# New instruction orders from the third normalisation to the loop, and a loop whose second bank goes by ScalarE and Pool

### Which function is being tuned?

```python
# block 2 (cut to what matters)
n = layernorm(x)                         # the third normalisation
q = softmax(Wq n + bq, over 16 dims)     # 8 heads of 16; per image and point
k = softmax(Wk n + bk, over the points); v = Wv n + bv
x = x + Wo (q (k^T v)) + bo              # linear attention
n = layernorm(x)                         # the fourth normalisation
r = softmax(mean over images of Wr n + br)   # weights of 8 experts
for e in range(8):                       # the loop at the end
    h = relu(bn1(W1[e] n)); z = relu(bn2(W2[e] h))
    x = x + r[e] * (Wo[e] z + bo[e])
```

### What was edited?

Nothing is computed otherwise. The part behind the first block's loop is cut into small functions, which each engine then calls in a new order; the parts of the program before that keep theirs.

- PE: the spread of the middle weights (L760 before) goes ahead of the third normalisation; the router's bias product behind it; keys and values come before the second pair of queries; the two `mixes` stand apart; in the fourth normalisation the last variance gets a bank of its own (7). The two `keep_clock` products ahead of the loop are gone, and the first middle product stands in their place.
- Loop: `UPS_AHEAD` is 3 instead of 5. Steps 0 and 1 are written out ahead of it. The bank of the second half is copied by ScalarE into `HALF` (`f_half_out`) and added to `X` by Pool; VectorE adds the first bank only, but both for the last group. The last middle product goes into two free banks of the up products and stands one step ahead.
- VectorE, ScalarE and Pool: other orders of the same instructions; each of the four weight copies is waited for where it is first used.

```diff
-UPS_AHEAD = 5
+UPS_AHEAD = 3
+        HALF = REL[:, N:]
...
         def var_bank(n, q):
-            return 3 if n == 3 else 2 + q % 2
+            return (3, 3, 3, 7)[q] if n == 3 else 2 + q % 2
...
+        FB_COUNT = (2, 3, 4, 5)
+        def middle_tile(t):
+            return PS[:, Z1_BANK[t % 2]] if t // 2 == STEPS - 1 else tile_of(t, Z2_BANK)
...
             def f_mid(s):
                 pe.wait_ge(h1_ready, 2 * s + 2)
-                if s:
+                if s == 0:
+                    pe.wait_ge(ln_taken, 4 * NQ - 1)
+                    pe.wait_ge(xc_copied, 4 * NQ)
+                    pe.wait_ge(w2s_ready, HALVES)
+                elif s < STEPS - 1:
                     pe.wait_ge(hw_ready, 2 * s - 1)
+                if s == 1:
+                    pe.wait_ge(fb_out, 1)
...
             def f_down(s):
-                if p == 0 and u:
-                    pe.wait_ge(x4_ready, 2 * u)
+                if s == 0:
+                    pe.wait_ge(fw_dve, 2)
+                    pe.wait_ge(fw_act, 2)
+                elif p == 0:
+                    pe.wait_ge(x4_ready, 2 * u - 1)
+                    pe.wait_ge(fw_act, 2 + u)
                 pe.wait_ge(hw_ready, 2 * s + 2)
...
-            for s in range(STEPS):
+            f_up(3)
+            f_weights_spread(2)
+            f_weights_spread(3)
+            f_mid(1)
+            f_up(4)
+            f_mid(2)
+            f_down(0)
+            f_down(1)
+            for s in range(2, STEPS):
                 if s + UPS_AHEAD < STEPS:
                     f_up(s + UPS_AHEAD)
-                if s + 1 < STEPS:
+                if s < STEPS - 2:
                     f_mid(s + 1)
+                if s == STEPS - 3:
+                    f_mid(STEPS - 1)
                 f_down(s)
...
+            def f_half_out(u):                                    # ScalarE
+                act.wait_ge(wo_done, PAIRS * (u + 1))
+                act.activation(HALF[:, cols(u)], PS[:, Y2_BANK[1]], ACT.Copy).then_inc(fw_act, 1)
...
+            for s in range(5, STEPS):
+                if s >= 7 and s % PAIRS == 3:
+                    f_half_out(s // PAIRS - 1)
+                f_h1(s)
...
             def f_add(u):                                         # VectorE
                 dve.wait_ge(wo_done, PAIRS * (u + 1))
                 dve.wait_ge(bias_added, 2 * u + 2)
-                dve.tensor_tensor(X[:, cols(u)], PS[:, Y2_BANK[0]], X[:, cols(u)], ALU.add).then_inc(x4_ready, 1)
-                dve.wait_ge(x4_ready, 2 * u + 1)
-                dve.tensor_tensor(X[:, cols(u)], PS[:, Y2_BANK[1]], X[:, cols(u)], ALU.add).then_inc(x4_ready, 1)
+                if u:
+                    dve.wait_ge(x4_ready, 2 * u)
+                dve.tensor_tensor(X[:, cols(u)], PS[:, Y2_BANK[0]], X[:, cols(u)], ALU.add).then_inc(x4_ready, 1)
...
+            for u in range(NQ - 1):                               # Pool
+                pool.wait_ge(fw_act, 3 + u)
+                pool.wait_ge(x4_ready, 2 * u + 1)
+                pool.tensor_tensor(X[:, cols(u)], X[:, cols(u)], HALF[:, cols(u)], ALU.add).then_inc(x4_ready, 1)
```

More of the change, by code:

```diff
@@ new lines, in _ @@
+            router_bias()
+            queries(0)
+            keys(0)
+            keys(1)
+            keys(2)
+            values(0)
+            keys(3)
+            values(1)
+            queries(1)
+            values_turn()
+            keys_turn(0)
+            keys_turn(1)
+            queries(2)
+            contexts()
+            queries_back(0)
+            heads()
+            queries_back(1)
+            mixes(0)
+            queries_back(2)
+            queries(3)
+            mixes(1)
@@ new lines, in _ @@
+            queries_back(3)
+            queries_back(4)
+            attend(0)
+            attend(1)
+            queries_back(5)
+            center3(0)
+            attend(2)
+            center3(1)
+            ln_pe_var(pe, 3, 0)
+            queries_back(6)
+            queries_back(7)
+            ln_pe_var(pe, 3, 1)
+            attend(3)
+            center3(2)
+            center3(3)
+            f_up(0)
+            ln_pe_var(pe, 3, 2)
+            ln_pe_var(pe, 3, 3)
+            f_route(0)
```

596 lines of the change are left out of this document (338 added, 258 removed).

### Where does the old version spend its time?

The page is one execution under the profiler, slowest core; times in us unless marked ns, Lnnn a source line. Parts: engine busy times, 40 slices in busy tenths (PEclk is TensorE's granted clock), DMA queues, the critical chain, the costliest instruction groups (busy, mean ns, idle before and its releaser), DMA issues.

```text
span 207.5 us, 3486 instructions
## 1 busy us (share of the span) xinstructions
PE 181.6 (87%) x1265; PEld 76.4 (37%) x1265; DVE 141.2 (68%) x311; ACT 110.7 (53%) x183; POOL 75.5 (36%) x105
## 2 busy tenths in 40 slices
PE   6986679869999899999999889799889999999880
PEld 4324632234254222222245568352233454332220
DVE  2468888769658848888976885856356257574852
ACT  2198848404787966453027676736675555555000
POOL 8480097620870130414553297673304500000000
PEclk9999655587999999999999996999999999999999
DMA  5629338000000000000000000000000000202022
GB/s 163 173 54 134 52 108 329 0 0 3 0 0 5 0 3 0 0 0 3 0 0 5 0 0 3 0 0 3 2 0 0 3 0 5 49 0 52 0 54 51
DMA packets 5761, 6.50 MB, mean 31 GB/s; under 512 B 2008, under 2 KB 5368, under 8 KB 5616
## 3 DMA queue, kind: packets, MB, share of 16 engines
q1 hardware_dynamic: 5024, 5.62, 10.5%
q10 hardware_dynamic: 720, 0.66, 1.4%
HBM read 4.01 MB, written 1.05 MB: 24 GB/s over the span
## 4 chain that ended last, share of the span: by engine, by line
PE 58%; DVE 20%; ACT 8%; issue 6%; POOL 4%; DMA 2%; DVEq 0%; SPq 0%; ACTq 0%
PE ps L722 7%; PE ps L382 6%; PE ps L893 5%; PE ps L673 5%; PE ps L940 5%; PE ps L927 5%; PE ps L589 3%; PE ps L367 3%; PE ps L570 2%; ACT hidden_of_all_tokens L392 2%; DVE hidden_of_all_tokens L1296 2%; ACT hidden_of_all_tokens L1103 2%; PE ps L853 2%; PE ps L692 2%; DMA x_resid<-in_x 2%
## 5 line engine op out<-in xcount | busy, mean ns | idle before, releaser
L1705 DVE SCALAR_TENSOR_TENSOR gated_x<-ps,bn_shift_negated,hidden_of_all_tokens 128x512 f32<-128x512 f32 x32 | 22.5, 745 | 16.2 <-PE ps L930 16.0
L1201 ACT ACTIVATE hidden_of_all_tokens<-ps,bn_shift,bn_scale 128x512 f32<-128x512 f32 x32 | 23.1, 773 | 14.0 <-PE ps L893 14.0
L1103 ACT ACTIVATE hidden_of_all_tokens<-ps,weights 128x512 f32<-128x512 f32 x32 | 19.9, 685 | 9.1 <-PE ps L673 8.9
L1557 DVE TENSOR_TENSOR hidden_of_all_tokens<-hidden_of_all_tokens,ps 128x512 f32<-128x512 f32 x32 | 20.5, 682 | 5.8 <-PE ps L692 5.7
L386 POOL TENSOR_TENSOR hidden_of_all_tokens<-hidden_of_all_tokens 128x512 f32<-128x512 f32 x16 | 18.1, 1149 | 15.9 <-DVE hidden_of_all_tokens L404 12.1
L392 ACT ACTIVATE hidden_of_all_tokens<-ps,weights 128x512 f32<-128x512 f32 x16 | 10.9, 683 | 23.8 <-PE ps L382 23.1
L411 DVE TENSOR_TENSOR x_normed<-hidden_of_all_tokens 128x512 f32<-128x512 f32 x16 | 12.5, 782 | 12.6 <-ACT hidden_of_all_tokens L394 12.4
L893 PE MATMUL ps<-x_normed,weights 64*64 64x512 f32 x128 | 20.8, 598 | 0.3 <-ACT hidden_of_all_tokens L1201 0.2
L382 PE MATMUL ps<-hidden_of_all_tokens,weights 128*128 128x512 f32 x32 | 16.9, 624 | 2.3 <-POOL hidden_of_all_tokens L386 1.3
L940 PE MATMUL ps<-gated_x,weights 64*64 64x512 f32 x32 | 16.5, 595 | 2.0 <-DVE x_resid L1713 1.4
L673 PE MATMUL ps<-x_normed,weights 64*64 64x512 f32 x128 | 17.4, 612 | 1.0 <-ACT hidden_of_all_tokens L1103 1.0
(11 more groups left out here) (289 smaller groups left out, 383.9 us busy)
## 6 DMA issues: line engine op xcount, KB each, us to landing
weights<-in_weights SPq DMA_DIRECT2D x1, 2087.5 KB, 8.1
out_x<-x_resid SPq DMA_DIRECT2D x8, 128.0 KB, 2.4
hidden_of_all_tokens<-hidden_of_all_tokens SPq DMA_DIRECT2D x7, 128.0 KB, 3.7
x_resid<-in_x ACTq DMA_DIRECT2D x4, 128.0 KB, 3.5
x_resid<-in_x SPq DMA_DIRECT2D x4, 128.0 KB, 3.7
weights<-in_weights SPq DMA_DIRECT2D x1, 419.0 KB, 6.1
taps_shifted<-taps_padded SPq DMA_DIRECT2D x9, 18.1 KB
weights<-in_weights SPq DMA_DIRECT2D x1, 130.0 KB, 2.3
```

The lines of the kernel that those rows point to most:

```text
L1103: act.activation(HID[:, cols(t)], tile_of(t, Z_BANK), ACT.Gelu, bias=w("b1", cols=slice(p, p + 1))).then_inc(gelu_done, 1)
L1201: act.activation(h1_tile(t), tile_of(t, Z1_BANK), ACT.Relu, bias=bn_c[:, p:p + 1], scale=bn_a[:, p:p + 1]).then_inc(h1_ready, 1)
L1557: dve.tensor_tensor(HID[:, cols(t)], HID[:, cols(t)], cb, ALU.mult).then_inc(hs_ready, 1)
L1705: dve.scalar_tensor_tensor(HW[:, t % PAIRS].rearrange("p (b n) -> p b n", n=N), tile_of(t, Z2_BANK).rearrange("p (b n) -> p b n", n=N), ne ...
```

### How fast was the old version?

| | us |
|---|---|
| median of 3 runs | 209.35 |
| lowest and highest | 208.19, 209.94 |
| the profiled execution | 209.46 |
| its span, first to last instruction | 207.5 |
| mean granted clock of TensorE | 0.932 of full |

### What was expected?

Pool was taken to pace the attention, a serial chain the fourth normalisation, PE the loop. Gains 1.8 + 1.05 + 2.64 + 1.06 + 1.69 = 8.24 us from 209.46 gave 201.2 us, 1.5 either way; the range was 199.3 to 205.2 us.

### Did it help?

The edit saved 3.5% of the run time.

The changed kernel takes **201.56 us**, the median of four runs (201.1 to 203.15); the kernel before took 209.64 in the same series. The ratio is 0.9648, 95% interval 0.9579 to 0.9718, so the gain is 7.4 us, between 5.9 and 8.8. The forecast was 201.2 us. In a second series on another chip the change took 203.78 us and the ratio was 0.9679 (0.961 to 0.9748), a gain of 6.8 us. The other runs left no trace.

What follows compares the result with a forecast made beforehand.

Steps and rivals of the forecast that it cites:

- Third normalisation: PE's order ahead of the attention: no gain counted, with one product of 0.86 us either way as bound.
- Attention: Pool's query passes: idle falls from 5.7 to 3.5 us, so the last pass ends 1.8 us earlier.
- the second maximum: VectorE in the attention: taken before the keys' scaling, it starts Pool's second pass at about 117.75 instead of 119.42.
- the dip: Half clock at 124.90 in the attention; the better case without it: 1.55 us less, 199.7 us, chance 0.05.
- the old lengths: Attention: the new lists were followed with instruction lengths from the old order, giving Pool idle of 3.5 us.
- Fourth normalisation: From Pool's last query product to the last scaled group: earlier logarithm and own variance bank, together 1.05 us.
- the early logarithm: Fourth normalisation: first group's logarithm between the last two query copies cuts a loss of about 1.0 us to 0.3.
- Start of the loop: From the weights' parts to steady work: first scaled product needs only its own weight copy; gain 2.64 us.
- the second rival: Low clock at the loop's start: one dip costs 1.55 us more, 202.8 us, chance 0.11.
- No clock cost without fillers: Loop's start: up 2 and middle 0 replace the fillers, full clock stays, nothing counted.
- New groups: Loop at the second and third group: first down product no longer waits, 2 x 0.53 = 1.06 us.
- the end: Last hidden tiles to last addition: 8.65 us against 13.78 with four products more (3.44 us), gain 1.69 us.

Runs made afterwards that it cites:

- the second traces: Repeat profiles of both kernels without edits: the changed kernel again, ratio 0.9679 to the kernel before; the kernel before again, ratio 0.9996.
- the run with the old lists: Changed kernel with the attention's and fourth normalisation's orders as before on all four engines, loop new, against the kernel before: ratio 0.9713.
- The run with all four weight tiles first: Changed kernel, but VectorE's first scaled product waits for all four weight tiles as before, against the kernel before: 206.44 us, ratio 0.9809.
- the run with the late maximum: Changed kernel with the second query maximum behind both of the keys' scalings on VectorE, as before, against the kernel before: ratio 0.9644.

### Why the prediction came out

*The number* was right, 201.2 against 201.56, but that it came so near is luck. At full clock the second traces show 6.74 us of the 8.24: two terms were too high, the third normalisation by 0.76 and the attention by 0.68 us, both to the same side. With 6.74 us the forecast would have been 202.7 us, which lies in the range too; the second series took 203.78 us. The rest of the first series' gain is not told apart from how the clock falls.

*Third normalisation*, counted at nothing: it costs 0.76 us. The step that failed is "the same products in another order on a busy PE". The work is the same, but the product moved to the front stands ahead of a chain over four engines, and what it left behind is a gap. The bound of 0.86 held it.

*Attention*, 1.8 us: the first trace shows 2.62, of which 1.48 was the low clock of the earlier trace rows, which the base had by chance; the second traces show 1.12, and the run with the old lists 1.30. I had set the dip aside as a rival, mostly hidden by Pool; it was all on Pool's path. The term that I argued with most, the second maximum, is worth nothing: the third pass waits behind the same scalings (idle 1.28 in place of the 0.7 I gave it), and "the old lengths" did not hold for the first of them.

*Fourth normalisation*, 1.05 us: measured 0.98, in 148.41 + 0.69 = 149.10, and less the 0.65 of the earlier part 148.45, as forecast; to the hundredth only because the base's low clock made up for the two terms above. The parts were mis-sized: the bank 0.52 in place of 0.35, the early logarithm with the rest of the lists 0.15 in place of 0.7; 0.3 is open.

*Start of the loop*, 2.64 us: 18.36 - 1.72 - 13.93 = 2.71 at full clock. The profiled run shows only 1.34: the low clock took 1.37, where the second rival had put 1.55. Its chance was put at 0.11; one trace of eight has it, or two of nine.

*New groups*, 1.06, and *the end*, 1.69: 2.57 to 2.58 us at both groups, twice 0.53, and 13.78 - 3.44 - 8.72 = 1.62. In the end 0.68 is the later up products, 0.26 the last middle product and 0.19 the fourth group's addition; 0.49 is open.

*No clock cost without fillers*: not so in each run. A clock under 1.00 behind 150 us, which the prediction named as a sign of being wrong, came in the very first trace; on the mean it costs 0.17 to 0.3 us, less than the 0.96 of the fillers in the run that has them. The seven of eight traces without fillers and at full clock show that the fillers were not needed for it.

The Trainium skill ("TensorE: Matmul & The Clock Gate", Part 1, What's actually happening) says that the throttled state is the default and that activity releases it. The run with all four weight tiles first agrees in so far as PE waits there at half clock; the first trace of the change does not by this alone, since from 156 to 157 us PE was busy for 1.00 of 1 us and the clock fell in it, to a mean of 0.72.

### What carries over to other kernels?

An instruction moved ahead of the first link of a chain over several engines can cost its whole length, also on a busy engine (0.76 us here for a product of 0.67); the place for it is a gap behind that link. Lengths read from the old order hold only as long as the same passes run beside each other. Take two traces of each kernel before a term rests on a stretch that has a low clock in it; a second draw moved the base here by 1.5 us. Where one late wait is removed, check the next one of its kind before counting the gain, as with the second and third maximum. By the stretches of its trace the version with the third normalisation's old order is the one to keep.

### What did the hardware show?

VectorE's scaling of the keys by a reciprocal (128x256) took 0.35 us while Pool was idle and 1.18 us beside a Pool pass. The second trace of the change, Pool and VectorE, and then VectorE in the run with the late maximum, whose first scaling starts 0.08 us before Pool's first pass ends and the second while Pool is idle:

```profile
121.14 1.06 POOL L1999 TENSOR_TENSOR gated_x<-gated_x,query_max 128x512 f32<-128x512 f32 x1 [0.36 <-DVE query_max L1747]
```

```profile
121.17 1.18 DVE L1738 TENSOR_SCALAR hidden_of_all_tokens<-hidden_of_all_tokens,key_reciprocal 128x256 f32<-128x256 f32 x1
```

```profile
118.57 0.35 DVE L1738 TENSOR_SCALAR hidden_of_all_tokens<-hidden_of_all_tokens,key_reciprocal 128x256 f32<-128x256 f32 x1
```

The long one starts 0.03 us after the pass's start and ends 0.15 after the pass's end, so it looks as if it had waited for the whole pass. The first scaling takes 1.18 us in all ten traces with the early maximum and 0.35 in the four others. The Trainium skill ("GPSIMD Engine Reference", section 8, Key points) says that GpSimd shares its SBUF interfaces with VectorE and contends with VectorE instructions in a 2-port perf mode or with two SBUF inputs. The row agrees that there is contention; which of the two forms this instruction is, no run here shows. A maximum (0.68 us) and a group sum (0.69 us) keep their length beside Pool, at 129.34 and 130.07 in the second trace of the change. The other surprise is the spread of the part ahead of the change: 105.7 to 110.1 us for the same first part in the traces, more than any term of this change.
